# Causal attention on TensorE: score products and key products of one group issued as two mixed halves on four row tiles

**Trace summary.** One profiled execution on the slowest core, in us unless ns is written; L12 is line 12 of the kernel. 1 busy time (PEld: TensorE's weight loads), 2 busy tenths in 40 slices (PEclk: granted clock), 3 DMA queues, 4 the chain that ended last, 5 costly groups with the idle time before them and its releaser, 6 DMA issues. The chain is left out here.

```text
span 1026.5 us, 22289 instructions
## 1 busy us (share of the span) xinstructions
PE 830.5 (81%) x7657; PEld 632.3 (62%) x7658; DVE 590.0 (57%) x1478; ACT 490.0 (48%) x1150; POOL 552.7 (54%) x719
## 2 busy tenths in 40 slices
PE   6999999998999999988245877787877787777956
PEld 3566666665666666655214777677777786767922
DVE  4677777786777777772793434344434344443535
ACT  1376776666676766665662322222222232232337
POOL 5145555555555555555304565565665666565643
PEclk9999999999999999997566999888989889998989
DMA  5233343333443333320491111111111111111168
GB/s 162 97 118 108 126 129 123 107 124 101 129 130 115 110 128 116 111 72 8 169 166 35 39 43 40 42 46 39 45 42 40 45 44 43 42 42 43 40 213 289
DMA packets 71595, 93.96 MB, mean 92 GB/s; under 512 B 10336, under 2 KB 50016, under 8 KB 71232
## 3 DMA queue, kind: packets, MB, share of 16 engines
q1 hardware_dynamic: 62640, 74.21, 23.4%
q0 software_dynamic: 8704, 17.98, 6.8%
q10 hardware_dynamic: 144, 0.35, 0.1%
HBM read 56.26 MB, written 34.14 MB: 88 GB/s over the span
## 5 line engine op out<-in xcount | busy, mean ns | idle before, releaser
L235 POOL TENSOR_SCALAR_AFFINE_SELECT probs<-probs 128x512 f32<-128x512 f32 x256 | 163.1, 637 | 209.1 <-ACT probs L306 209.1
L306 ACT ACTIVATE probs<-ps_st 128x768 f32<-128x768 f32 x256 | 207.8, 812 | 119.4 <-PE ps_st L566 116.7
L369 DVE TENSOR_REDUCE neg_max<-ps_s 128x6 f32<-128x768 f32 x256 | 232.4, 948 | 53.4 <-PE ps_s L553 52.7
L1105 ACT ACTIVATE act_a<-ps_a 128x352 f32<-128x352 f32 x136 | 63.6, 468 | 307.1 <-remote 164.3
L1086 POOL DMA_INDIRECT picked_rows<-rows_out,pairs x136 | 134.4, 988 | 130.3 <-ACT rows_out L1109 104.0
L1079 POOL DMA_INDIRECT xg<-x_rows,pairs x136 | 132.1, 971 | 79.8 <-issue 40.8
L1143 DVE TENSOR_TENSOR x_low<-ps_xy,x_high 128x128 fp32r<-128x128 f32 x136 | 39.2, 288 | 199.1 <-ACT x_high L1113 121.2
L1214 PE MATMUL ps_xy<-w_sb,h_t 128*128 (+1 forms) x816 | 126.3, 295 | 1.7 <-ACT rows_out L1109 1.7
L1214 PEld LDWEIGHTS ps_xy<-w_sb,h_t 128*128 128x128 f32 (+1 forms) x816 | 117.5, 208 | 7.7 <-issue 7.5
L566 PE MATMUL ps_st<-dense 32*128 32x256 f32 (+1 forms) x1024 | 110.2, 293 | 6.7 <-DMA dense<-shift_t 3.9
L583 PE MATMUL ps_o<-probs,v_ext 128*32 128x256 f32 (+1 forms) x2048 | 113.4, 341 | 0.0
(11 more groups left out here) (181 smaller groups left out, 1422.6 us busy)
## 6 DMA issues: line engine op xcount, KB each, us to landing
dense_rows<-split SPq DMA_DIRECT2D x32, 512.0 KB, 2.7
dense<-dense_rows SPq DMA_DIRECT2D x64, 256.0 KB
dense<-dense_rows SPq DMA_DIRECT2D x64, 128.0 KB
pick<-picked_rows SPq DMA_DIRECT2D x16, 512.0 KB, 6.0
x_rows<-y_all SPq DMA_DIRECT2D x8, 520.0 KB, 9.5
xt_sb<-xt SPq DMA_DIRECT2D x32, 128.0 KB, 3.1
x_sb<-x SPq DMA_DIRECT2D x32, 128.0 KB, 2.4
out<-normal SPq DMA_DIRECT2D x16, 256.0 KB
```

Source lines behind the costliest of these rows:

```text
L235: last = pool.affine_select(out=part, in_=part, compare_op=ALU.is_ge, fill=0.0, base=0, pattern=[[0, 2 * BLOCKS], [1, P]], channel_multipl ...
L306: act.activation(probs[:, g, 2 * half:2 * half + 2, 0:L + P], ps_st[:, :, 0:L + P], ACT.Exp, scale=float(HEAD_DIM) ** -0.5).then_inc(exp_d ...
L369: v.tensor_reduce(out=neg_max[:, h * GROUP + j:h * GROUP + j + 2, :], in_=ps_s[:, j:j + 2, 0:L + P].rearrange("p b (c t) -> p b c t", t=P) ...
```

**Timings so far.**

| what | before |
|---|---|
| time, median of 3 runs | 1028.18 us (1027.98 to 1030.35) |
| the profiled execution: its time, its span | 1028.28 us, 1026.5 us |
| 40 to 340 us of the span (attention in steady state): PE, DVE, ACT, POOL busy | 277.60, 222.20, 205.24, 159.40 us |
| the same stretch: granted clock of TensorE | 1.00 |
| the same stretch: records of the transposition of maxima (L534), two in each visit | 44 |
| the same stretch: PE idle before the scores, released by row maxima (L369) | 10.1 us in 21 waits |
| the same stretch: PE idle before the transposition of heads (L512), released by L360 | 6.1 us |
| the same stretch: PE idle before key products, released by the DMA of shifts | 3.4 us |

**Reference program.**

```python
qkv = x @ qkv_w.T + qkv_b                      # 32 x 256 x 384, split into q, k, v of 16 heads
att = einsum('bhqd,bhkd->bhqk', q, k) / sqrt(8)
att = where(tril(ones(256, 256)), att, -inf)   # causal
att = softmax(att, axis=-1)
out = einsum('bhqk,bhkd->bhqd', att, v)
x = layernorm(x + out @ out_w.T + out_b)       # then experts, and a second layernorm
```

**Patch.** Scores run seven groups ahead instead of six. One group's work on TensorE goes in two halves. Half 0 has the scores of heads 2 and 3 and the key products of heads 0 and 1; half 1 has the scores of heads 0 and 1 and the key products of heads 2 and 3. Within a half, two matmuls of the one kind alternate with two of the other. The causal masks follow their half, and VectorE takes the maxima of heads 2 and 3 first. The order of some smaller VectorE work within a visit changes (low parts of the split between the two maxima, statistics in group 3), and the DMA of shifts is sent two groups before and two groups after the loads of the dense operands, with a semaphore for each group.

```diff
-LAG = 6
+LAG = 7
+CAUSAL_ORDER = ((2, 3), (0, 1))
...
 (queue of SyncE, in each visit)
                 if has(b + 1):
                     wait(sp, shift_taken, b + 1)
-                    for g in range(GROUPS):
-                        sp.dma_start(dense[SHIFT_ROW::SHIFT_STEP, (b + 1) % DENSE_RING, g, 0, :].bitcast(F32),
-                                     shift_t[2 * GROUP * g:2 * GROUP * (g + 1), :].bitcast(F32)).then_inc(
-                            shift_landed[(b + 1) % 2], 16)
+                    send_shift(b + 1, 0)
+                    send_shift(b + 1, 1)
                 if has(b + 3):
                     wait_landed(sp, rows_written, b + 3)
...
+                if has(b + 1):
+                    send_shift(b + 1, 2)
+                    send_shift(b + 1, 3)
...
 (VectorE)
-                j = 2 * half
+                j = CAUSAL_ORDER[half][0]
                 v.tensor_reduce(out=neg_max[:, h * GROUP + j:h * GROUP + j + 2, :],
...
                         row_max(sb_, h, 0)
+                    if g == LOW_STEP and has(b + 3):
+                        take_low(b + 3)
+                    if g == 3 and has(b - 2):
+                        statistics(b - 2)
+                    if has(sb_):
                         row_max(sb_, h, 1)
                     if h == GROUPS - 1 and has(sb_):
                         make_parts(sb_)
-                    if g == LOW_STEP and has(b + 3):
-                        take_low(b + 3)
-                    if g == 2 and has(b - 2):
-                        statistics(b - 2)
...
 (TensorE)
-            def scores(b, h, heads_of):
-                if h == 0:
+            def score_products(b, h, pos):
+                if h == 0 and pos == 0:
                     wait_landed(pe, dense_landed, b, DENSE_LOADS)
                 if GROUPS * b + h:
-                    pe.wait_ge(max_done, 2 * (GROUPS * b + h - 1) + heads_of[-1] // 2 + 1)
+                    pe.wait_ge(max_done, 2 * (GROUPS * b + h - 1) + pos + 1)
                 p = b % DENSE_RING
-                for k in range(BLOCKS - 1, -1, -1):
-                    for j in heads_of:
+
+                def of_block(k):
+                    for j in CAUSAL_ORDER[pos]:
                         rows = slice(QUAD * j, QUAD * (j + 1))
                         out = ps_s[:, j, 0:L] if k else ps_s[:, j, L:L + P]
                         mm(out, dense[rows, p, h, 0, k * P:(k + 1) * P], dense[rows, p, h, 1, 0:(k + 1) * P],
                            start=k == 1, stop=False)
+                return of_block
...
-            def products(b, g, half):
-                if g == 0 and half == 0:
-                    wait_landed(pe, shift_landed, b, GROUPS)
+            def key_products(b, g, half):
+                if half == 0:
+                    wait_landed(pe, shift_landed[g], b)
                 if 2 * (GROUPS * b + g) + half:
                     pe.wait_ge(exp_done, 2 * (GROUPS * b + g) + half)
...
+            def products(b, g, pos):
+                sb_, h = scores_at(b, g)
+                scored = score_products(sb_, h, pos) if has(sb_) else None
+                keyed = key_products(b, g, pos) if has(b) else None
+                for turn in range(2):
+                    if scored:
+                        scored(1 - turn)
+                    if keyed:
+                        keyed(turn)
...
                 for g in range(GROUPS):
-                    sb_, h = scores_at(b, g)
-                    if has(sb_) and not has(b):
-                        for pair in ((0, 1), (2, 3)):
-                            scores(sb_, h, pair)
-                            causal(pair)
-                    elif has(sb_):
-                        scores(sb_, h, range(GROUP))
-                    if has(b):
-                        products(b, g, 0)
+                    scored = has(scores_at(b, g)[0])
+                    products(b, g, 0)
                     if g == 0 and has(b - 2):
                         project(b - 2)
-                    if has(sb_) and has(b):
-                        causal((0, 1))
-                        causal((2, 3))
+                    if scored:
+                        causal(0)
...
-                    if has(b):
-                        products(b, g, 1)
+                    products(b, g, 1)
+                    if scored:
+                        causal(1)
```

More of the change, by code:

```diff
@@ L110, in attention @@
         dense_landed = [sem(f"dense_landed{i}") for i in range(DENSE_RING)]
-        shift_landed = [sem(f"shift_landed{i}") for i in range(2)]
+        shift_landed = [[sem(f"shift_landed{i}_{g}") for i in range(2)] for g in range(GROUPS)]
         split_made, high_ready, split_taken = map(sem, ("split_made", "high_ready", "split_taken"))
@@ L164, in load_xt, with send_shift @@
                 sp.dma_start(xt_sb[:, b % XT_RING, :], xt_v[b]).then_inc(xt_landed[b % XT_RING], 16)
+            def send_shift(b, g):
+                sp.dma_start(dense[SHIFT_ROW::SHIFT_STEP, b % DENSE_RING, g, 0, :].bitcast(F32),
+                             shift_t[2 * GROUP * g:2 * GROUP * (g + 1), :].bitcast(F32)).then_inc(
+                    shift_landed[g][b % 2], 16)
             load_xt(0)
@@ L276, in take_shift @@
                 wait(act, shift_turned, b)
-                wait_landed(act, shift_landed, b - 1, GROUPS)
+                for g in range(GROUPS):
+                    wait_landed(act, shift_landed[g], b - 1)
                 act.activation(shift_t[:], ps_o[0:2 * HEADS, L:2 * L], ACT.Copy).then_inc(shift_taken, 1)
@@ L459, in _ @@
                         make_parts(sb_)
-                    if g == LOW_STEP and has(b + 3):
-                        take_low(b + 3)
-                    if g == 2 and has(b - 2):
-                        statistics(b - 2)
+                    if g == 2 and has(b - 1):
+                        take_sums(b - 1)
                     c, steps = steps_at(b, g)
@@ L466, in _ @@
                         choose(c, step)
-                    if g == 2 and has(b - 1):
-                        take_sums(b - 1)
                 if b == FIRST:
@@ L549, in scores, with causal @@
                            start=k == 1, stop=False)
-            def causal(heads_of):
-                for j in heads_of:
+                return of_block
+            def causal(pos):
+                for j in CAUSAL_ORDER[pos]:
                     last = mm(ps_s[:, j, P:L + P], ident_bf[:], mask_bf[:], start=False, stop=True)
                 last.then_inc(s_done, 1)
-            def products(b, g, half):
-                if g == 0 and half == 0:
-                    wait_landed(pe, shift_landed, b, GROUPS)
+            def key_products(b, g, half):
+                if half == 0:
+                    wait_landed(pe, shift_landed[g], b)
                 if 2 * (GROUPS * b + g) + half:
@@ L561, in products, with of_block @@
                 p = b % DENSE_RING
-                for k in range(BLOCKS):
+                def of_block(k):
                     for c in range(2):
@@ L567, in products @@
                                   start=True, stop=True)
-                last.then_inc(st_done, 1)
+                    if k == 1:
+                        last.then_inc(st_done, 1)
+                return of_block
+            def products(b, g, pos):
[7 more added lines that the diff above has]
+                        keyed(turn)
             def weighted(b, m, side):
```

**Predicted.** The prediction took TensorE to bound steady attention, with its own work falling to near 11 us but the key-product loop holding visits at 12.6 us. Saving 1.0 us in 32 visits takes 1028 us to 996, range 974 to 1016.

**Effect.** New time over old: 0.9608, so faster.

| what | before | after |
|---|---|---|
| time, median of 10 runs | 1029.27 us (1024.95 to 1035.11) | 989.99 us (986.24 to 992.36) |
| ratio after to before, 95% interval | | 0.9608 (0.9583 to 0.9634) |
| the profiled execution: its time, its span | 1028.28, 1026.5 us | 991.81, 990.1 us |
| 27 visits in steady attention, from VectorE's reading of the projection in one to the same in another | 66.53 to 443.93 us: 13.98 us each | 66.45 to 408.00 us: 12.65 us each |
| the shortest and usual visit | 13.76 us | 12.60 us |

The whole gain lies in attention: routing starts 38.8 us earlier, and routing, experts and the last LayerNorm, whose code is the same, take 2.4 us more. 27 visits times 1.33 us are 36 us of it. From 100 to 340 us the granted clock was 1.00 before and after, so the visits are compared at the same clock.

What follows compares the result with a forecast made beforehand.

Steps and rivals of the forecast that it cites:

- TensorE bounds attention: Steady attention: TensorE, busy 277.60 of 300 us at granted clock 1.00, sets the time, against VectorE 222.20 and ScalarE 205.24.
- A mixed half costs 0.29 us, so a group saves 0.39 and a visit 1.6 us: Score and key products on TensorE: two mixed halves take 0.58 us instead of 0.97 in each group.
- Masks stay: Causal masks on TensorE: their work remains as before, with no change of time reckoned.
- Much of TensorE's 1.0 us of idle time shrinks: TensorE's idle 1.0 us per visit, for maxima, low parts and shifts, should shrink through maxima by halves, shifts by group.
- The loop through the one copy of the key products stops the gain: 12.6 us in a visit: Products, exponential, next products: 1.47 us a loop, eight halves 11.8 us; with some halves stretched by ScalarE's copies, 12.6 us.
- A visit of before takes 13.6 us, so 32 us are saved: Attention: each of 32 visits falls from 13.6 to 12.6 us, saving 1.0 us, all of it on the path.
- The way to end slower: dense operands a group too late: Scores a group earlier: dense operands land too late, half a microsecond net per visit, 1044 us; chance of slower 0.08.

**Why the prediction was right, and where its terms were off.**

The main cause is that score products and key products of a half lie on four different row tiles and stream together. Four key products alone took 0.37 us before; the eight matmuls of a half take 0.38 us. With the two kinds put on the same two tiles, by the order of the heads alone, a half takes 0.62 us, a visit 14.12 us instead of 12.65 and the kernel 1049.67 us instead of 990 (11 us of that were lost in the first visits, where the granted clock stood at 0.50 for some 30 us). But the pairing pays in full only with the new schedule: with six groups of lead and the old order on VectorE the paired kernel takes 1010.33 us, and the schedule without the pairing takes 1038.04 us, longer than before (1023.9 us beside both). In a visit, with the new DMA of shifts in all, the pairing alone saves 0.19 us, the schedule alone costs 0.50, and both save 1.12. The gain is a joint one and not the sum of two parts.

- *TensorE bounds attention.* Right. It was busy in 92.5% of the stretch before and is in 94.4% after, and the visit followed its time: 13.98 us to 12.65.
- *A mixed half costs 0.29 us, so a group saves 0.39 and a visit 1.6 us.* The direction was right, the size was not. A half costs 0.38 us, a group saves 0.21 (0.97 to 0.76) and a visit 0.84. The 0.29 had been read from the start of the score matmuls to the start of key products behind them. Those start on two of the row tiles while scores are still recorded as running (0.45 us by their modelled end, 0.28 to the key products); the masks use all rows, and start 0.38 us behind the start of a half. The price of a step must be read up to a follower of the same kind as the new one.
- *Masks stay.* They did not: split into two and two they take 2.33 us in a visit instead of 2.05. This term was missing.
- *Much of TensorE's 1.0 us of idle time shrinks.* Right for the waits that it named, which gave more than I had reckoned, but other waits took part of their place. Waits for maxima (10.1 us in 300 us before), for low parts (6.1) and for shifts (3.4) left the list of TensorE's own waits. In an undisturbed visit the steps other than scores, key products and masks fell from 7.57 to 6.96 us with the same work: the projection and the transpositions lost 1.10 us of waits, and new waits for exponentials took 0.49 back. All of TensorE's idle time, by its busy share, fell only from 1.04 to 0.71 us in a visit. The waits for shifts went with their new transfers; for the others the lead of seven groups and VectorE's new order are needed: without them the minima and low parts hold up TensorE, and the visit is 13.58 us.
- *The loop through the one copy of the key products stops the gain: 12.6 us in a visit.* The number was right, 12.60 in the usual visit. The loop measures 1.45 us, against 1.47 reckoned, and is now TensorE's largest wait (11.4 us in 300). But eight loops are 11.6 us, and TensorE's own work is 11.9 us: both are near, and neither alone makes the 12.6. TensorE's own work had been put near 11 us, so that the visit came out as reckoned was partly luck: the halves and the masks took more than their terms, and the loop was not the one limit.
- *A visit of before takes 13.6 us, so 32 us are saved.* The visit was counted from records at the edges of a window; from start to start it is 13.76 us where nothing disturbs it and 13.98 on average. The 0.2 us between the two were late shifts: with the new DMA of shifts alone, all visits are 13.77 us and the time falls by 0.4%. So 1.33 us fell from each visit instead of 1.0, and 39 us came instead of 32.
- *The way to end slower: dense operands a group too late.* The danger was there and was met by the change itself. With all four shifts sent ahead of the dense loads again, the waits of weight loads for these operands rise from 3.4 us (6 times) to 18.8 us (24 times) in 300 us, and the kernel takes 1000.01 us. As changed, they cost 1.2 us of TensorE's time in that stretch.

What stays open: which of the lead and VectorE's order carries more of the 0.93 us in a visit (13.58 to 12.65) that separate the paired kernel on the old schedule from the changed one; they were only taken back together. Nor is it shown what a longer lead gives to unpaired matmuls with the old order on VectorE.

**What to carry to other kernels.**

Where matmuls use only part of the array's rows, look for other matmuls that need the remaining rows at that moment, even of another stage: here four of them came nearly free beside four others. Price such a pairing up to the next step that needs the whole array, and count what is split up for it. When TensorE's steps get shorter, what feeds them must come earlier too: with the same reordered transfers, which alone brought 0.4%, pairing on the old schedule brought 1.3%, pairing with a longer lead and a new order on VectorE 3.9%.

**What the hardware showed that I had not expected.**

By the records of this case, matmuls on free row tiles start ahead of earlier ones in the program whose tiles are taken. With the order key, key, score, score in a half, the first scores started at 303.34 us and the second pair of key products, which stands ahead of them in the program, at 303.55; the half took 0.39 us against 0.38 in the alternating order, and the kernel 990.23 us against 989.99. The Trainium skill ("TensorE: Matmul & The Clock Gate", The mechanism) says that matmuls start and end strictly in program order, while a weight load for another row group can be pulled ahead of running matmuls; the starts recorded here differ, and the unchanged time goes with the starts.

Splitting four consecutive full-array mask matmuls into two and two cost 0.28 us a visit, from 2.05 to 2.33 us.
